# Key weights by converting transfers, a block's small copies on GpSimd, rotor phases by iota and ScalarE

## What was changed

The key weights are loaded by GpSimd-issued transfers that convert to bf16 on the way, quarter by quarter in turn with those of the value weights; nothing scales them any more. The factor 10/2pi goes into the first layer norm's reciprocal root instead, and both gates, which scale the values, are divided by it once (`v_g`). The row of 0 to 511 is made by an iota on GpSimd instead of a transfer. ScalarE computes for all eight rotors the turns and the turns plus a rounding constant, ahead of its other work; VectorE makes the fraction from both in one operation, for rotors 0 to 2 before the first block and for 3 to 7 inside blocks 0 to 4. The copies of a block's first column, last column and carried sums leave VectorE (15 counted steps a block become 12) and go to GpSimd, whose program is now written block by block with its layer norms and transfers put between. The copies are left out in the last chunk where nothing reads them.

```diff
-NP = 15
+NP = 12
+SK = PH / TPI
...
-            s.dma_start(out=TROW, in_=trow_d).then_inc(d_t, 16)
...
-            for h in range(4):
-                s.dma_start(
-                    out=WSTAGE.rearrange("p (g c) -> p g c", c=1024)[:, :, h * 256:h * 256 + 256],
-                    in_=wk_d.rearrange("(g p) c -> p g c", p=128)[:, :, h * 256:h * 256 + 256]
-                ).then_inc(d_wk[h], 16)
...
+            g.iota(TROW, [[1, 512]], base=0, channel_multiplier=0,
+                   allow_small_or_imprecise_dtypes=True).then_inc(p_t, 1)
             chained(g.memset(NHALF, -0.5))
+            for i in range(2):
+                g.memset(SC2[i].rearrange("p (i t) -> p i t", i=2)[:, :, 0], 0.0).then_inc(p_sc0, 4)
...
+            cast_kv(WK, wk_d, 0, d_wk[0])
             g.wait_ge(d_x0[0], 16)
-            cast_wv(0)
+            cast_kv(WV, wv_d, 0, d_wv[0])
             for t in range(4):
                 root(t)
             for h in range(1, 4):
-                cast_wv(h)
-            g.wait_ge(v_fb, 1)
-            g.wait_ge(d_t, 16)
-            for b in range(4, 8):
-                chained(g.tensor_scalar(ROTP[0], TROW, FB[:, b:b + 1], None, ALU.mult))
-                chained(g.tensor_scalar(ROTP[1], ROTP[0], MAGIC, None, ALU.add))
-                chained(g.tensor_scalar(ROTP[1], ROTP[1], MAGIC, None, ALU.subtract))
-                g.tensor_tensor(FROT[:, b * 512:b * 512 + 512], ROTP[1], ROTP[0], ALU.subtract
-                                ).then_inc(p_rf, 1)
-                g.wait_ge(p_rf, b - 3)
-            g.wait_ge(v_wk, 1)
-            g.wait_ge(a_wk, 3)
+                cast_kv(WK, wk_d, h, d_wk[h])
+                cast_kv(WV, wv_d, h, d_wv[h])
             cast_w(ring(0), woa_d, d_rc[0])
             cast_w(ring(1), wts_d, d_rc[1])
-            for k in range(NCH):
+            def first_column(i):
+                sc = SC2[i % 2].rearrange("p (i t) -> p i t", i=2)
+                g.wait_ge(p_last, i - 7)
+                g.wait_ge(v_p, (i - 2) * NP + 10)
+                g.tensor_copy(sc[:, :, 0], LAST[:, 2 * (i % 8):2 * (i % 8) + 2]).then_inc(p_sc0, 1)
+            def last_column(i):
+                sc = SC2[i % 2].rearrange("p (i t) -> p i t", i=2)
+                g.wait_ge(a_c, i + 1)
+                if i > 7:
+                    g.wait_ge(p_sc0, i + 1)
+                g.tensor_copy(LAST[:, 2 * (i % 8):2 * (i % 8) + 2], sc[:, :, 512]).then_inc(p_last, 1)
+            def carry(i):
+                z = S4.rearrange("p (i t) -> p i t", i=4)
+                g.wait_ge(v_p, i * NP + 6)
+                g.tensor_copy(CAR[:, 4 * (i % 8):4 * (i % 8) + 4], z[:, :, 511]).then_inc(p_cc, 1)
+            for i in range(32):
+                k, s = i // 8, i % 8
...
+                if s == 2 and old:
+                    ln(1, j, 1)
...
+                if s == 5 and old:
+                    ln(2, j, 1)
+                if 7 <= i < 31:
+                    first_column(i + 1)
+                if more:
+                    last_column(i)
+                    carry(i)
+                if s == (3 if k == 0 else 0) and more:
                     ln(0, k + 1, 0)
+                if s == 1 and old:
                     ln(1, j, 0)
...
+                if s == (4 if k == 0 else 3) and more:
                     ln(0, k + 1, 1)
+                if s == 4 and old:
+                    ln(2, j, 0)
...
+                if s == 6 and more:
+                    turn(k, 0)
+                if s == 6 and old:
                     for t in range(4):
                         load_xa(k, t)
...
@@ VectorE
+            v.tensor_scalar(VECS[:, 16:32], VECS[:, 16:32], 1.0 / SK, None, ALU.mult).then_inc(v_g, 1)
             def rotor(b):
-                v.tensor_scalar(ROTU, TROW, FB[:, b:b + 1], None, ALU.mult).then_inc(v_rt, 1)
-                v.wait_ge(v_rt, 2 * b + 1)
-                v.tensor_scalar(ROTN, ROTU, MAGIC, MAGIC, ALU.add, ALU.subtract
-                                ).then_inc(v_rt, 1)
-                v.wait_ge(v_rt, 2 * b + 2)
-                v.tensor_sub(FROT[:, b * 512:b * 512 + 512], ROTN, ROTU).then_inc(v_rf, 1)
+                f = FROT[:, b * 512:b * 512 + 512]
+                v.wait_ge(a_un, 2 * b + 2)
+                v.scalar_tensor_tensor(f, NROT[:, b * 512:b * 512 + 512], MAGIC, f,
+                                       ALU.subtract, ALU.subtract).then_inc(v_rf, 1)
...
-                if k == 0:
-                    v.memset(sc[:, :, 0], 0.0).then_inc(v_p, 1)
-                else:
-                    v.tensor_copy(sc[:, :, 0], last).then_inc(v_p, 1)
-                v.wait_ge(v_p, b + 4)
+                v.wait_ge(p_sc0, max(i + 1, 8))
                 v.wait_ge(a_c, i + 1)
-                v.tensor_copy(last, sc[:, :, 512]).then_inc(v_p, 1)
                 v.tensor_tensor(q_[:, 0:2], twice(v1, 512), sc[:, :, 0:512], ALU.mult
                                 ).then_inc(v_p, 1)
...
-                v.tensor_copy(CAR[:, 4 * s:4 * s + 4], z_[:, :, 511]).then_inc(v_p, 1)
...
+                v.wait_ge(v_p, b + 10)
+                if k < NCH - 1:
+                    v.wait_ge(p_cc, i + 1)
                 v.tensor_tensor(z_[:, 0:2], q_[:, 0:2], q_[:, 2:4], ALU.add).then_inc(v_p, 1)
...
+                    if s < 5 and place == 2:
+                        rotor(s + 3)
...
-            v.wait_ge(d_wk[0], 16)
-            v.tensor_scalar(WK.rearrange("p (g c) -> p g c", c=1024)[:, :, 0:256],
-                            WSTAGE.rearrange("p (g c) -> p g c", c=1024)[:, :, 0:256],
-                            PH / TPI, None, ALU.mult).then_inc(v_wk, 1)
-            for b in range(1, 4):
+            for b in range(1, 3):
                 rotor(b)
...
@@ ScalarE
+            def turns(b):
+                s_.activation(FROT[:, b * 512:b * 512 + 512], TROW, AF.Copy,
+                              scale=FB[:, b:b + 1]).then_inc(a_un, 1)
+                s_.activation(NROT[:, b * 512:b * 512 + 512], TROW, AF.Identity,
+                              scale=FB[:, b:b + 1], bias=CNT[:, 0:1]).then_inc(a_un, 1)
...
+                if 2 <= i < 26:
+                    s_.wait_ge(p_last, i - 1)
                 s_.activation(sc[:, 1, 1:513], FR, AF.Sin, scale=-TPI).then_inc(a_s, 1)
...
+            s_.wait_ge(p_t, 1)
+            for b in range(8):
+                turns(b)
             rotor(0)
...
-            wk_scale(1)
+            s_.wait_ge(v_g, 1)
             waves(0)
...
-                    if r in (1, 2):
-                        wk_scale(r + 1)
```

More of the change, by code:

```diff
@@ L241, in build_program @@
     vecs_d = din("vecs", [128, 56])
-    trow_d = din("trow", [128, 512])
     bv_d, bo_d = din("bvb", [128, D]), din("bob", [128, D])
@@ L300, in build_program @@
         FROT = RING[:, 16384:24576].bitcast(F32)
-        WSTAGE = RING[:, 0:16384].bitcast(F32)
-        ROTU, ROTN = Q4[:, 0:1024].bitcast(F32), S4[:, 0:1024].bitcast(F32)
-        ROTP = (XNS[:, 0:1024].bitcast(F32), XNS[:, 1024:2048].bitcast(F32))
+        NROT = XNS[:].bitcast(F32)
         at[0] = 0
@@ L335, in sem @@
             return e(nc.semaphore(name))
-        d_c, d_t, d_bv, d_bo = sem("d_c"), sem("d_t"), sem("d_bv"), sem("d_bo")
+        d_c, d_bv, d_bo = sem("d_c"), sem("d_bv"), sem("d_bo")
         d_id = sem("d_id")
@@ L354, in build_program @@
         d_xd = tuple(sem("d_xd%d" % i) for i in range(4))
-        v_ini, v_fb, v_rt, v_rf, v_r5 = sem("v_ini"), sem("v_fb"), sem("v_rt"), sem("v_rf"), sem("v_r5")
-        v_fr, v_p, v_wk = sem("v_fr"), sem("v_p"), sem("v_wk")
+        v_ini, v_fb, v_rf, v_r5 = sem("v_ini"), sem("v_fb"), sem("v_rf"), sem("v_r5")
+        v_fr, v_p, v_g = sem("v_fr"), sem("v_p"), sem("v_g")
         v_wo, v_ff, v_vv = sem("v_wo"), sem("v_ff"), sem("v_vv")
@@ L360, in build_program @@
         v_e, v_bs, v_mv, v_den, v_nm = sem("v_e"), sem("v_bs"), sem("v_mv"), sem("v_den"), sem("v_nm")
-        a_rot, a_rab, a_wk, a_sg = sem("a_rot"), sem("a_rab"), sem("a_wk"), sem("a_sg")
+        a_rot, a_rab, a_sg = sem("a_rot"), sem("a_rab"), sem("a_sg")
         a_t, a_v, a_s, a_ab, a_c = sem("a_t"), sem("a_v"), sem("a_s"), sem("a_ab"), sem("a_c")
@@ L370, in build_program @@
         p_own, p_car, p_one, p_bo, p_r4 = sem("p_own"), sem("p_car"), sem("p_one"), sem("p_bo"), sem("p_r4")
-        p_rf = sem("p_rf")
+        p_t, a_un = sem("p_t"), sem("a_un")
+        p_sc0, p_last, p_cc = sem("p_sc0"), sem("p_last"), sem("p_cc")
         def xa(t):
@@ L618, in ln @@
                 chained(g.tensor_scalar(m, t0, 1.0 / D, None, ALU.mult))
-                chained(g.tensor_tensor(t0, m, m, ALU.mult))
+                sk = SK if n == 0 else 1.0
+                if n == 0:
+                    chained(g.tensor_scalar(t0, t0, 1.0 / (D * SK), None, ALU.mult))
+                    chained(g.tensor_tensor(t0, t0, t0, ALU.mult))
+                else:
+                    chained(g.tensor_tensor(t0, m, m, ALU.mult))
                 g.wait_ge(a_sq, n_sq(n, k, t) + (2 if n == 0 else 1))
```

(112 more changed lines are left out.)

## The program it belongs to

```
# x: (8, 2048, 1024); every step adds to x
k = exp(1j * 10 * (ln(x) @ Wk));  v = ln(x) @ Wv
rotor[t] = exp(1j * t * freqs)
pos   = real(cumsum(v * rotor) * conj(rotor)) / sqrt(t + 1)
assoc = real(cumsum(v * conj(roll(k, 1))) * k) / sqrt(t + 1)     # the shifted k is 0 at t = 0
x = x + (pos * gate[0] + assoc * gate[1]) @ Wo
x = x + ln(x) @ sign(weight).T
x = x + causal_attention(ln(x); Wq, Wk, Wv, Wo, biases; 16 heads, windows of 256 tokens as batch)
x = x + ln(x) @ sign(weight).T
```

## The kernel as it stood

| | |
|---|---|
| time, median of 3 runs | 825.78 us |
| profiled execution, its own time | 827.38 us |
| its span on the slowest core | 825.8 us |
| busy: TensorE, VectorE, ScalarE, GpSimd | 716.0, 563.0, 528.3, 226.2 us |
| VectorE busy in 50 to 100, 100 to 150, 150 to 200, 200 to 250 us | 47.23, 44.73, 42.93, 47.41 us |
| TensorE busy in the same | 26.18, 38.58, 43.34, 48.29 us |
| TensorE busy in 250 to 300, 300 to 350, 350 to 400 us | 49.74, 49.00, 49.74 us |
| GpSimd busy in 0 to 50, 50 to 100 us | 34.68, 11.48 us |

### One profiled run, no edit

How to read it: one execution, slowest core, us unless ns; L and a number is a source line. 1 busy time by engine, 2 the same in 40 slices (tenths; PEclk the granted TensorE clock), 3 DMA queues, 4 the chain that set the end, 5 groups by cost and what they waited for, 6 DMA issues and landing times.

```text
span 825.8 us, 18763 instructions; the slowest of 8 cores (822.2 to 825.8 us)
## 1 busy us (share of the span) xinstructions
PE 716.0 (87%) x6163; PEld 381.5 (46%) x6272; DVE 563.0 (68%) x1087; ACT 528.3 (64%) x688; POOL 226.2 (27%) x409
## 2 busy tenths in 40 slices
PE   1654686969999999999899999999999989988987
PEld 1212233434444544445344555555555555555553
DVE  5999999798997879978876754433453552453356
ACT  2799768763777655657223367777777777786750
POOL 4932133220313302112031311114322421423210
PEclk9978888879999999999999999999999999999999
DMA  9949999994559963339965832412404103201102
GB/s 220 220 112 179 227 162 227 203 225 155 205 143 181 299 219 132 140 115 298 310 208 180 285 108 75 142 53 104 141 29 143 63 2 125 83 2 52 53 22 83
DMA packets 43742, 122.32 MB, mean 148 GB/s; under 512 B 3584, under 2 KB 22016, under 8 KB 40576
## 3 DMA queue, kind: packets, MB, share of 16 engines
q1 hardware_dynamic: 29792, 74.98, 29.7%
q0 software_dynamic: 12128, 20.97, 15.5%
q10 hardware_dynamic: 1728, 25.17, 9.1%
HBM read 105.28 MB, written 36.80 MB: 172 GB/s over the span
## 4 chain that ended last, share of the span: by engine, by line
PE 56%; DVE 18%; issue 15%; ACT 7%; DMA 1%; POOL 1%; DVEq 1%; ACTq 0%; SPq 0%; POOLq 0%
PE PTR L1007 18%; PE PJB L999 6%; PE PKV L774 6%; DVE R L1145 5%; ACT R L1676 4%; PE PKV L971 4%; PE PJA L781 4%; PE PJB L781 4%; PE PJA L971 4%; PE PTR L789 2%; PE PJB L774 2%; PE PJA L774 2%; DVE R L1196 1%; PE PKV L1007 1%; DMA X<-x 1%
## 5 line engine op out<-in xcount | busy, mean ns | idle before, releaser
L1676 ACT ACTIVATE R<-PKV 128x1024 bf16<-128x1024 f32 x108 | 110.5, 1023 | 76.9 <-PE PKV L971 74.9
L774 PE MATMUL PKV<-R 128*128 128x512 bf16 x500 | 134.6, 417 | 26.4 <-DVE R L1121 22.2
L1676 ACT ACTIVATE R<-PJA 128x1024 bf16<-128x1024 f32 x116 | 118.1, 1018 | 0.0
L742 POOL TENSOR_SCALAR_AFFINE_SELECT R<-R 128x256 bf16<-128x256 bf16 x128 | 49.0, 408 | 200.4 <-ACT R L1678 200.4
L999 PEld LDWEIGHTS PJB<-R 128*128 128x128 bf16 x2176 | 84.5, 97 | 30.9 <-issue 0.4
L774 PEld LDWEIGHTS PKV<-R 128*128 128x128 bf16 x512 | 52.5, 105 | 95.1 <-issue 50.1
L999 PE MATMUL PJB<-R 128*128 128x65 bf16 x2176 | 89.0, 193 | 0.0
L1007 PE MATMUL PTR<-RING,XNS 128*128 128x512 bf16 x298 | 74.9, 380 | 9.9 <-issue 4.3
L789 PE MATMUL PTR<-IDENTB,LNB 128*128 128x128 bf16 x496 | 41.7, 234 | 42.3 <-DVE LNB L1216 22.8
L971 PE MATMUL PJA<-R 64*128 64x256 bf16 (+1 forms) x576 | 54.3, 265 | 9.5 <-ACT R L1676 8.2
L1007 PE MATMUL PTR<-XNS,RING 128*128 128x512 bf16 x237 | 58.0, 380 | 3.9 <-issue 2.2
(11 more groups left out here) (160 smaller groups left out, 1327.7 us busy)
## 6 DMA issues: line engine op xcount, KB each, us to landing
X<-x SPq DMA_DIRECT2D x16, 512.0 KB, 17.6
RING<-woa_s ACTq DMA_DIRECT2D x3, 2048.0 KB, 14.7
x_s<-X SPq DMA_DIRECT2D x12, 512.0 KB, 14.8
X<-x POOLq DMA_DIRECT2D x12, 512.0 KB, 8.9
RING<-wq_s ACTq DMA_DIRECT2D x3, 2048.0 KB, 11.4
RING<-x_s SPq DMA_DIRECT2D x12, 512.0 KB, 4.1
y<-RING SPq DMA_DIRECT2D x12, 512.0 KB, 2.7
RING<-wk SPq DMA_DIRECT2D x4, 1024.0 KB, 23.2
```

What stands on the lines that cost most here:

```text
L742: ins = g.affine_select(x, x, [[0, 2], [1, 128]], ALU.is_ge, 0.0, base=0, channel_multiplier=-1)
L774: ins = t_.matmul(out, w[:, i * 1024 + c0:i * 1024 + c0 + 128], src[:, i * 512:i * 512 + 512], start=(i == 0), stop=(i == 7))
L1676: s_.activation(pb, ps[:], AF.Exp, scale=0.125).then_inc(a_exp, 1)
```

## A guess before measuring

Waits were taken to run mostly over VectorE until about 245 us, later for long stretches over TensorE. 4 us (blocks 0 and 1) plus 6 (chunks 1 to 3) made 10: 825.8 to 816 us, 8 in 10 between 807 and 826.

## Measured

Run time stayed within half a per cent, down by 0.23%.

The changed kernel took 824.32 us (median of 20 runs) against 825.78 us before: a ratio of 0.9977, with a 95% interval of 0.9967 to 0.9988. That is 1.9 us faster (0.23% of 825.78), a small gain but a real one; 10 us were forecast, and the time lies inside the range given, near its upper end. The ratios compare only executions in the chip's faster state, which is why they differ a little from those of the medians. The profiled execution shown here took 824.41 us, with a span of 822.9 us.

The account below looks back on a forecast made before the run.

Parts of the forecast that it names:

- A steady block saves 0.46 us: In a steady block, first and last column copies hold VectorE 0.39 us, the carry's cast about 0.07: 0.46 a block.
- 13 of 24 blocks of chunks 1 to 3 run at VectorE's pace, so 6 us: In chunks 1 to 3 perhaps 13 of 24 blocks run at VectorE's pace, gaining 6 us; the others wait for TensorE.
- 4 us from blocks 0 and 1, nothing from the start: Blocks 0 and 1 gain 4 us; the start's 2.5 us is not booked, as key transfers may delay x 1 to 4.
- Later rotors and copies cancel in chunk 0: In chunk 0 five later rotor operations of about 0.68 us each eat the gain from the moved copies: zero.
- The way to the other side: VectorE's last sum per block waits for GpSimd's carry copy; 1 us lost in 24 blocks, near 845 us; any slowdown 0.10.

## Afterwards

### Why the prediction was wrong

The forecast was 10 us, 4 from blocks 0 and 1 (with nothing booked for the start before them) and 6 from chunks 1 to 3; 1.9 us came (ratio 0.9977, 0.9967 to 0.9988). The direction and the price of a copy were right. The measured time lies inside the range of 807 to 826 us by the width of the range, not by the sum. The step that failed is the 6 us: VectorE's saving in the blocks where VectorE set the pace was counted as time of the kernel, and the new wait for GpSimd's carry copy, which the prediction named, stood at nothing in the sum. Chunks 1 to 3 up to block 29 became 0.2 us longer.

**The main cause.** The first chunk gained, and from chunk 1 on the gain was paid back or not usable. In the profiled executions (means over 8 cores) the start, up to VectorE's first operation on block 0's phase, and chunk 0 (blocks 0 to 7) are together 2.9 us shorter than before; chunk 1 (blocks 8 to 15) is 0.55 us longer, which such single executions do not resolve, chunk 2 (blocks 16 to 23) 0.25 us and the first six blocks of chunk 3 0.06 us shorter. The rest, blocks 30 and 31 and all of attention, is 0.9 us shorter; it took 439.8 to 441.0 us in the three kernels with the column copies on VectorE and 438.7 to 439.3 in the five others. Two different things hold the later chunks.

- **Chunk 1: the carry's hand-off to GpSimd.** With the carry copy alone put back on VectorE, chunk 1 fell from 100.84 to 97.29 us, 3.55 us, and the kernel to a ratio of 0.9959 (0.9939 to 0.9980), an interval that overlaps that of the change. That is 3.0 us below the 100.29 us of before, so there was a gain to be had in chunk 1, and the hand-off hid it. Some 2 us of the 3.55 are direct: block 10 fell from 12.43 to 11.13 us and block 13 from 11.37 to 10.71, the two blocks in which the copy stood behind a layer norm, and in the first of which VectorE's last sum waited 1.03 us in the trace. Another 1.4 us lie in blocks 8 and 11, which wait for TensorE (12.85 to 12.12 and 14.91 to 14.29 us). Their times go with TensorE's granted clock: block 8 took 10.99 us at a clock of 1.00 in the change and 11.01 with the carry copy on VectorE, and 13.69 at 0.79 and 13.72 at 0.78. So block 8's part is no direct cost of the hand-off; whether the hand-off's waits bring the lower clock about more often stays open.
- **Chunks 2 and 3: TensorE.** It is busy for 102.46 of chunk 2's 103.60 us. With the copies left out altogether, on either engine, chunk 2 was no shorter than in the changed kernel (103.04 us on seven cores, 107.44 on one, against 102.87) and blocks 24 to 29 the same to 0.03 us. With one matmul in eight left out of the key and value products these stages were 2.1 and 1.5 us shorter. The hand-off's waits cost nothing here either: with the carry copy back on VectorE, blocks 18 and 21 were 1.04 and 0.69 us shorter, and blocks 19 and 22 took 0.98 and 0.67 us of it back. VectorE time saved there had no price. A delay that reaches TensorE does have one: with the layer norms put behind the copies in GpSimd's list, TensorE waited 2.7 us for them in chunk 2 on the slowest core, and the chunk took 105.55 us.

**"A steady block saves 0.46 us": right.** Blocks at VectorE's pace fell by 0.40 to 0.42 us (12.33 to 11.92, 12.57 to 12.15, 8.75 to 8.35).

**"13 of 24 blocks of chunks 1 to 3 run at VectorE's pace, so 6 us": wrong.** In the trace before (slowest core), VectorE made up over a quarter of the chain of waits in ten of blocks 8 to 29. But only seven of them became 0.40 us or more shorter, 3.3 us together, and this shortened chunk 2 and the first six blocks of chunk 3 by 0.3 us in all. TensorE's busy time of 49.0 to 49.7 us in each 50 us from 250 us on stood in the table of before and was the stronger evidence: a chain follows one of several paths that are nearly equal, and shortening that one shows the next. What blocks at VectorE's pace saved, the next waits for TensorE took: blocks 24 and 25 fell by 0.46 and 0.80 us, and blocks 27 and 29 rose by 0.69 and 0.58.

**"4 us from blocks 0 and 1, nothing from the start": the first nearly right, the second too good.** Blocks 0 and 1 fell from 22.96 to 19.33 us between the first multiplications of blocks 0 and 2, but the first multiplication came 1.5 us later, at 31.74 instead of 30.20. With the rotors alone on the kernel before, blocks 0 and 1 took 20.08 us; with the key transfers too, and all copies still on VectorE, they took 20.07, so taking the key scaling off ScalarE and VectorE gave nothing there on balance, and the copies gave the remaining 0.7. The key transfers delayed the start: TensorE's first product began at 24.40 us against 22.68 before, and in the slowest core's trace it waited 2.34 us for them, where the normalized x had been what it waited for. The prediction named a delay of the x tile instead; the delay was real but came by the key weights themselves, and the last statistics of x began at the same time as before (13.20 against 13.17 us).

**"Later rotors and copies cancel in chunk 0": nearly right.** Blocks 2 to 7 together fell by 0.85 us: blocks 2 to 4, which carry a later rotor, rose by 0.2 us each, and the three behind them fell by 0.4 to 0.7. Without the copies on VectorE all of chunk 0 is 3.5 us shorter (79.21 us with them, 75.71 without).

**The way to the other side was the right one, too large.** The prediction feared 1 us lost in each of 24 blocks by VectorE's wait for GpSimd's carry copy. VectorE did wait for it: 3.4 us in 9 waits over the whole span of the slowest core. It cost nothing where TensorE was the limit, and some 2 us in chunk 1.

### What to carry to other kernels

Before time on an engine is given a price, look at each stage for how full the others are: an engine that is busy 99% of a stage, as TensorE was in the third chunk here, caps every gain from elsewhere, whatever the chain of waits passes through. A tiny operation that moves to an idle engine brings a hand-off with it, so compare the whole wait with the operation: here 0.15 us of VectorE work became a copy of 1.07 us on average, behind whatever stood in that engine's list. Move results that are needed much later (with only the copies of first and last columns on GpSimd chunk 0 took 76.06 us, against 79.21 with all copies on VectorE), and leave with the producer those that it wants back in the same block; changing the order in the other list only moves the wait: with the layer norms behind the copies the kernel's ratio to the one before was 1.0012 (0.9993 to 1.0032), against 0.9977.

### What the runs showed of the hardware

A GpSimd copy of 128x4 elements took 0.21 us while VectorE stood still (139.86 us in the trace of the changed kernel) and 3.06 us beside four VectorE multiplications and subtractions, ending where the last of them ended (127.4 us). The Trainium skill says in "SBUF — State Buffer", section "Who interferes with whom", that a VectorE operation with two SBUF inputs and a GpSimd operation that reads SBUF exclude each other, and the second to issue is blocked until the first finishes. The trace agrees. Of the 24 copies on this core, the slowest, 15 ended with the VectorE operation that was running when they began (0.48 to 0.65 us); 6 were held through several in a row until the last of them ended (2.35 to 3.07 us). What decides between the two stays open, and the average of 1,073 ns is a mean of both.

TensorE's clock is the other. Over the 10 us in which block 8 of the changed kernel begins, and over the next 10 us (us, busy us of TensorE and the others, then granted clock, DMA share, GB/s):

```profile
100.00:110.00 10.00, 5.88 (x15) 2.10 (x15) 7.78 (x14) 5.33 (x9) 4.43 (x10) 0.66 0.84 189
110.00:120.00 10.00, 10.00 (x48) 4.55 (x47) 9.08 (x18) 7.31 (x12) 4.06 (x10) 1.00 1.03 190
```

TensorE had waited 4.1 us for VectorE, and the first 16 matmuls behind that wait took 6.36 us in the chain of waits, against 3.45 us for 16 of the same line a little later: most of them ran at the lower of its two levels, 1.2 GHz, instead of 2.4 (the granted clock was 0.50 from 104 to 108 us and 1.00 from 110 us on). This makes the block's time jump between cores, from 10.99 us at a mean granted clock of 1.00 to 13.69 at 0.79 in the changed kernel, by more than the whole change is worth.
